# Transformer layer on eight cores: order of W_o's remainders, of the quotients and of two key tiles' sums in the attention loop

### Which function is being tuned?

```python
def _ternary_dequant(w):                      # groups of 128 inputs
    scale = clip(mean(abs(wg), -1), 1e-8)
    wn = wg / scale
    return where(wn > 0.5, 1, where(wn < -0.5, -1, 0)) * scale
q, k, v = (split_heads(x @ _ternary_dequant(w).T) for w in (w_q, w_k, w_v))
q, k = _apply_rope(q), _apply_rope(k)
probs = softmax(where(causal, -inf, q @ k.T * 32 ** -0.5))
x = layernorm(x + (probs @ v) @ _ternary_dequant(w_o).T)
fuse = silu(x @ w_gate * s_gate) * (x @ w_up * s_up)
x = layernorm(x + fuse @ w_down * s_down)
```

### What was edited?

W_o's remainders: magnitude and remainder of blocks 1, 2 and 3 move from two places ahead of the sum to six ahead (block 1) or three ahead (blocks 2 and 3). The quotient of the group in front: each step on VectorE moves one place ahead, the division two places; ScalarE rounds it behind tile 11 instead of 15, GpSimd takes the rest at 12 instead of 15 (13 in the last group). DIRECT goes from 12 to 14: TensorE adds up tiles 14 and 15 of each of the first three groups, VectorE adds tiles 12 and 13 too.

```diff
 SUM_AT = {5: 0, 11: 1, NJ + 12: 2, 2 * NJ + 12: 3}
-ABS_AT, SIGN_AT, QUANT_AT, HIGH_AT, LOW_AT = ({e + later: n for e, n in SUM_AT.items()}
-                                              for later in (-2, -1, 1, 7, 8))
+SIGN_AT, QUANT_AT, HIGH_AT, LOW_AT = ({e + later: n for e, n in SUM_AT.items()} for later in (-1, 1, 7, 8))
+ABS_AT = {3: 0, 5: 1, NJ + 9: 2, 2 * NJ + 9: 3}
...
-DIRECT = NJ - 4
+DIRECT = NJ - 2
...
                 g, i = divmod(e, NJ)
-                if g and i == (13 if e >= LAST else 15):
+                if g and i == 12:
                     low(g - 1)
...
-                if g and i == 15:
+                if g and i == 11:
                     high(g - 1)
...
-                if g and i == 5:
+                if g and i == 4:
                     if g == G - 1:
                         dve.wait_ge(moved_out, 1)
                     turn_sums(moved[:, 1, :] if g == G - 1 else ps_y[:, (g - 1) % 2, 1, :], g, all_blocks)
+                if g and i == 5:
+                    invert_turned(g, all_blocks)
                 if g and i == 6:
-                    invert_turned(g, all_blocks)
+                    spread(g, all_blocks)
                 if g and i == 7:
-                    spread(g, all_blocks)
-                if g and i == 9:
                     divide(g - 1)
```

### Where does the old version spend its time?

How to read it: one execution, slowest core, us unless ns; L and a number is a source line. 1 busy time by engine, 2 the same in 40 slices (tenths; PEclk the granted TensorE clock), 3 DMA queues, 4 the chain that set the end, 5 groups by cost and what they waited for, 6 DMA issues and landing times.

```text
span 268.4 us, 5572 instructions; the slowest of 8 cores (264.0 to 268.4 us)
## 1 busy us (share of the span) xinstructions
PE 256.4 (96%) x2125; PEld 213.4 (80%) x2125; DVE 201.5 (75%) x306; ACT 136.5 (51%) x228; POOL 133.7 (50%) x122
## 2 busy tenths in 40 slices
PE   7999999999999999999999999999899999999990
PEld 5777777888887888778787878878788889999990
DVE  2795878989986899976579989999796566621165
ACT  4579783156625222322138666767667456323324
POOL 3249677699953579997601344161431114532311
PEclk9999999999889999999999999999999999999998
DMA  6974699678099995489998999999700000000002
GB/s 160 308 237 127 219 367 244 262 302 295 29 279 266 297 241 219 172 215 338 331 303 280 321 325 342 337 320 336 300 5 2 0 2 1 2 0 0 5 0 78
DMA packets 18251, 52.82 MB, mean 197 GB/s; under 512 B 2000, under 2 KB 2512, under 8 KB 16080
## 3 DMA queue, kind: packets, MB, share of 16 engines
q1 hardware_dynamic: 18224, 52.46, 61.4%
HBM read 33.58 MB, written 18.87 MB: 195 GB/s over the span
## 4 chain that ended last, share of the span: by engine, by line
PE 78%; DVE 9%; POOL 5%; issue 4%; ACT 2%; DMA 1%; POOLq 0%; DVEq 0%; ACTq 0%
PE ps L459 32%; PE ps L1321 11%; PE ps L502 6%; PE ps L438 5%; DVE at_acc L1529 4%; PE ps L1333 4%; PE ps L1210 4%; PE ps L1158 3%; PE ps L1154 3%; PE ps L1276 2%; PE ps L519 1%; DMA v_all<-w_t 1%; DVE at_acc L1524 1%; PE ps L444 1%; DVE q_stack L1618 1%
## 5 line engine op out<-in xcount | busy, mean ns | idle before, releaser
L1449 ACT ACTIVATE at_probs<-ps 128x1024 f32<-128x1024 f32 (+9 forms) x48 | 36.1, 790 | 16.8 <-PE ps L1170 10.2
L1529 DVE TENSOR_TENSOR at_acc<-at_probs,at_acc 128x896 f32<-128x896 f32 (+9 forms) x38 | 37.1, 976 | 3.3 <-ACT at_probs L1449 0.6
L373 POOL TENSOR_TENSOR pj_rotated<-pj_rotated,pj_turned 128x512 f32<-128x512 f32 (+1 forms) x20 | 24.8, 1239 | 5.9 <-DVE pj_turned L747 5.1
L459 PE MATMUL ps<-wv_hi,xt_hi 128*128 128x512 f32 x64 | 27.2, 455 | 0.0
L459 PE MATMUL ps<-xt_hi,wk_hi 128*128 128x512 f32 x64 | 25.9, 404 | 0.0
L620 ACT ACTIVATE pj_k_hi<-pj_rotated 128x512 fp32r<-128x512 f32 x16 | 10.1, 630 | 30.7 <-POOL pj_rotated L373 28.8
L502 PE MATMUL ps<-pj_q_diag,pj_k_hi 128*128 128x256 f32 (+8 forms) x96 | 25.3, 348 | 0.2
L459 PE MATMUL ps<-xt_hi,wk_lo 128*128 128x512 f32 x64 | 25.2, 394 | 0.0
L459 PE MATMUL ps<-xt_lo,wk_hi 128*128 128x512 f32 x64 | 25.1, 393 | 0.0
L345 POOL TENSOR_TENSOR v_all<-v_all,pj_run_max 128x512 f32<-128x512 f32 x11 | 15.9, 1448 | 16.8 <-DVE v_all L706 16.7
L1683 DVE SCALAR_TENSOR_TENSOR v_all<-ps,s_gu,v_all 128x256 f32<-128x256 f32 x15 | 7.2, 483 | 22.4 <-PE ps L1321 19.2
(11 more groups left out here) (217 smaller groups left out, 653.3 us busy)
## 6 DMA issues: line engine op xcount, KB each, us to landing
parts<-pj_k_hi SPq DMA_DIRECT2D x32, 256.0 KB, 6.0
xt_hi<-parts SPq DMA_DIRECT2D x5, 1024.0 KB, 11.1
xt_lo<-parts SPq DMA_DIRECT2D x5, 1024.0 KB, 11.9
parts<-pj_run_max SPq DMA_DIRECT2D x1, 4096.0 KB, 21.2
parts<-pj_k_lo SPq DMA_DIRECT2D x16, 256.0 KB, 5.5
v_all<-w_t SPq DMA_DIRECT2D x12, 256.0 KB, 5.8
wk_lo<-parts SPq DMA_DIRECT2D x3, 1024.0 KB, 12.4
wk_hi<-parts SPq DMA_DIRECT2D x3, 1024.0 KB, 14.6
```

Source lines behind the costliest of these rows:

```text
L373: nc.gpsimd.tensor_tensor(rotated[:, u % 3, 0:w], rotated[:, u % 3, 0:w], turned[:, u % 2, 0:w], ALU.add).then_inc(rope_done, 1)
L459: last = nc.tensor.matmul(to, lhs, rhs, start=(k == 0 and n == 0), stop=(k == KC - 1 and n == 2))
L1449: nc.scalar.activation(to, here, ACT.Exp, scale=SCALE).then_inc(exp_done, 1)
L1529: nc.vector.tensor_tensor(a, p, a, ALU.add).then_inc(added, 1)
```

### What were the times without the change?

| what | value |
|---|---|
| median of 3 runs | 268.51 us (268.21 to 295.99) |
| the profiled execution's own time | 270.26 us |
| its span on the slowest core | 268.4 us (cores: 264.0 to 268.4) |
| granted TensorE clock, cores | 0.986 to 0.996 |
| busy: TensorE, weight loads | 256.4 us (96%), 213.4 us (80%) |
| busy: VectorE, ScalarE, GpSimd | 201.5 us (75%), 136.5 us (51%), 133.7 us (50%) |

### What did the forecast say?

TensorE was taken as the limit from 145 to 205 us. Waits 0.7 us plus dropped products 0.36 us less 0.25 us of new waits gave 0.8 us faster: 267.7 us, range 266.5 to 269.3.

### Did it help?

Change in run time: +0.41%.

The changed kernel takes 268.80 us (median of 20 runs, lowest 267.81), the kernel before 267.73 us in the same rounds. The ratio is 1.0041, 95% interval [1.0026, 1.0055]: 1.1 us slower, small but clear of zero. The forecast was 0.8 us faster.

A forecast was written before the change was run, and what follows sets the result against it.

The forecast's parts named there:

- VectorE's idle time read as slack: Attention groups one and two: VectorE's idle 1.0 and 1.6 us nearly fills up with the two additions per group.
- the term of 0.25 us: Attention loop: a quarter of a microsecond comes back in new short waits as VectorE nearly fills up.
- The size of the additions: VectorE, two more additions per group (256 and 192 elements): at most 1.1 us, by their width nearer 0.6 us.
- The two old waits: TensorE's waits for W_o's second-block remainder (0.4 us) and the quotient (0.3 us) should both go: 0.7 us.
- The products with ones: TensorE drops those for tiles 12 and 13 in three groups: eight per group, 0.12 us each group, together 0.36 us.
- ScalarE and the rounding: ScalarE's earlier rounding of y will wait for the quotient; exponentials behind it have about a microsecond in hand.
- its low part: The second rounding and its low part end before the output products need them, and gain nothing.
- The way to the other side: VectorE becomes the limit, delaying quotient, rounding, exponentials and scores: three groups cost 0.6 us each less 0.7 us, some 269.6 us.

### Why was the prediction wrong?

**The main cause.** The changed kernel is 1.1 us slower (ratio 1.0041) because VectorE adds two more key tiles per group in a loop where it had almost no slack. Setting DIRECT to 14 alone in the kernel before gave ratio 1.0041 (0.96 us on the medians); the changed kernel with DIRECT back at 12 gave 1.0001; the kernel before with VectorE's two additions per group put on top, TensorE's work untouched, gave 1.0059 (1.25 us, of which part is a stop of TensorE's that no wait explains); and the changed kernel with these additions cut to four elements gave 0.9979.

**Where the limit lies.** The forecast named TensorE as the limit, 15.71 of 16.00 us busy, with VectorE at 15.03. That was half of it: before the change TensorE was idle for 0.9 us of the attention loop's 62.2 us on core 3, and VectorE was within 0.6 us of being the limit too. Before the change the exponentials waited only for scores; after it they wait 6.4 us for additions (core 3), and TensorE waits 2.3 us for VectorE's mask and sums and for one exponential.

**The step that failed: VectorE's idle time read as slack.** The forecast took the 1.0 and 1.6 us in which VectorE was idle in groups one and two as room for the new additions, and booked 0.25 us for what would not fit. Most of that idle time is not room. Every addition waits for the one before it, since both write the same sum, and 0.09 us pass between two of them. In the whole attention loop on core 3 VectorE was idle for 3.7 us before the change and for 3.1 us after it, and 3.1 us on all eight cores after it: 0.6 us was the room. VectorE's busy time rose by 2.2 us, so 1.6 us came out as time on that core. In the forecast's sum that is the term of 0.25 us. The idle time had shown it before: from 143 to 201 us the waits for others that ended it add up to 0.7 us, while 3.7 us of it were idle (58.00 less 54.34 busy).

**The size of the additions.** The forecast put the two at 0.6 us per group, by their width; by the width of the two that it read them from (384 and 320 elements in 1.15 us) that would be 0.73 us. Undisturbed they took 0.42 and 0.35 us, 0.77 us per group, and VectorE's busy time rose by 0.7 us per group. One of the six took 1.25 us beside a product of GpSimd's, which brings their sum to 3.2 us. So this term was a little small and is not what failed. An addition of four elements took 0.16 us in the run that cut them short, so 0.16 us of the 0.42 us doesn't hang on the width. The Trainium skill (VectorE: DVE Perf Modes, "The TRN2 errata — SBUF-src ops pay a fixed extra latency per instruction") gives (N+151)/0.96 ns for a float32 addition, by which 256, 192 and four elements take an estimated 424, 357 and 161 ns; the trace agrees, with 0.42, 0.35 and 0.16 us.

**The two old waits.** The forecast said that the 0.4 us for W_o's second remainder and the 0.3 us for the quotient would go. Both went wherever remainder and quotient both stood earlier. The time did not follow: with the new orders and DIRECT at 12 the kernel was level with the one before, ratio 1.0001, though its interval, [0.9973, 1.0028], just reaches the 0.7 us. The attention loop of that kernel was not shorter but 0.5 us longer at the median (63.0 us). There TensorE stood still for 0.9 to 1.7 us, on all eight cores, between two products with ones of tile 15 in group one, where no semaphore is waited for. Before the change this stop took 0.2 to 0.5 us on three cores of eight, and another, at a value product of group two, 0.5 to 0.8 us on three. The forecast's own view of TensorE's waits held both, as its two longest lines, and the forecast passed over them. So a stop at least as long as the waits stood behind their place once they were gone, and took their gain. What makes the stop is open (see the last section).

**The products with ones.** The forecast put the eight dropped products per group at 0.12 us. The count was wrong: each tile's four products run as eight in the trace, so sixteen go per group, and in the chain of waits before they take 0.20 to 0.24 us, some 0.65 us in three groups instead of 0.36 us. The gain shows where it is made: with DIRECT at 14 alone the score product behind the first group's dropped products starts 0.19 us earlier on core 3. It doesn't last, as TensorE's busy time in the loop is 61.3 us before and 61.2 us after, and it is a quarter of the 0.77 us per group that it put on VectorE.

**ScalarE and the rounding.** The forecast let the early rounding wait for the quotient, harmlessly. It didn't even wait: the 2.2 us of such waits on core 3 vanished. With the quotient put back to its old places and DIRECT at 14, the attention loop took 64.3 us against 63.6 us; the early quotient is worth something where VectorE is late. The forecast also said that its low part gains nothing at the output products. That holds only while VectorE keeps up: with DIRECT at 14 alone TensorE waited 0.6 us for it there.

**The way to the other side.** It was named: VectorE becomes the limit, the next group's exponentials start late, 269.6 us, which is 1.1 us over its starting point. The first half of its path was right and the middle was not: the quotient was not late and ScalarE did not stand at the rounding. The additions themselves held up the exponentials' buffers, the mask and the sums. That its 1.1 us is also what was measured is partly luck, since it took off 0.7 us for two waits whose end, by themselves, moved nothing that could be measured.

### What carries over to other kernels?

Before moving work to an engine that is "94% busy", look at what ends its idle time: gaps of under 0.1 us between operations that depend on each other are part of the work, not room. The room is the idle time less those gaps: some 0.7 us here, where the busy share promised 3.7 us. Price a narrow VectorE operation by its fixed part and its width, and look at single durations, as one operation held up by GpSimd (1.25 us instead of 0.35 us) spoils a mean of three. And when a wait on the busiest engine is to be removed, the gain is only up to the next thing that stops it; taking both waits away alone moved the time by nothing that could be measured here.

### What did the runs show of the hardware?

**TensorE stops with nothing to wait for.** The rows are the time order of TensorE in the changed kernel with DIRECT back at 12, core 3 (start, us, engine, line):

```profile
169.88 0.23 PE L1217 MATMUL ps<-at_probs,ones 128*32 128x16 f32 x4
171.03 0.21 PE L1217 MATMUL ps<-at_probs,ones 128*32 128x16 f32 x2 [0.93 <-issue]
```

The stop sits at the same product in that kernel on all cores and lasts 0.9 to 1.7 us. A 16 KB packet of the instruction queue starts ahead of it. The DMA view of that kernel, core 3, 168.50 to 168.75 us (packets, MB, share):

```profile
q8 instruction: 1, 0.02, 22.6%
```

It starts between 168.50 and 168.75 us on core 3 (TensorE goes on at 171.03), 169.25 and 169.50 on core 5 (172.36), 170.50 and 170.75 on core 1 (173.02), and in the kernel before between 172.75 and 173.00 on core 0 (175.22). TensorE goes on some 2.2 to 3.1 us after the packet's start in all four. A packet ahead of a stop proves little, as ten or eleven of that queue start within the loop on every core, with a stop or without. But in the kernel before, this one starts 31.2 to 31.4 us after the first score product on the three cores with the stop and 30.7 to 31.1 us after it on the five without. Both fit instructions that come late to a stretch of dozens of very short products; no run tested it. With VectorE's additions on top of the kernel before, the stop is there on all eight cores (0.5 to 1.0 us). With DIRECT at 13 a 0.7 us stop stands elsewhere, at L1170 behind group two, on four cores (0.2 us on a fifth), and with DIRECT at 14 no kernel has one at that product. The Trainium skill (Runtime: NRT & Kernel Launch, "Instruction fetch mechanics") says that instructions are refilled in 16 KiB blocks and that this is mostly hidden; the packet's size in the trace agrees, and that it stays hidden here is not what these stops suggest.

**VectorE and GpSimd in each other's way.** Ahead of group two in the kernel before, VectorE's wide addition (L1524) started 0.15 us ahead of GpSimd's product, took 1.16 us, and the copy of 64 elements behind it took 1.28 us. Core 3, in order of time:

```profile
172.52 1.16 DVE L1524 TENSOR_TENSOR at_acc<-at_probs 128x960 f32<-128x960 f32 x1
172.67 2.15 POOL L1074 TENSOR_TENSOR at_w_abs<-at_w_abs,at_w_sign 128x512 f32<-128x512 f32 x1 [4.02 <-DVE at_w_abs L1536]
173.59 1.28 DVE L1526 COPY at_acc<-at_probs 128x64 f32<-128x64 f32 x1
```

After the change the GpSimd product came first:

```profile
173.30 1.29 POOL L1074 TENSOR_TENSOR at_w_abs<-at_w_abs,at_w_sign 128x512 f32<-128x512 f32 x1 [3.62 <-DVE at_w_abs L1536]
173.34 2.27 DVE L1524 TENSOR_TENSOR at_acc<-at_probs 128x960 f32<-128x960 f32 x1
175.53 0.18 DVE L1526 COPY at_acc<-at_probs 128x64 f32<-128x64 f32 x1
```

The one that starts second pays: GpSimd 0.9 us (2.15 against 1.29 us), VectorE's wide addition 1.1 us (2.27 against 1.16 us), its copy 1.1 us (1.28 against 0.18 us). For VectorE this pair takes the same, 2.44 and 2.45 us, so the collision here only moves from one operation to the next. Over the whole loop such stretching takes at most an estimated 13 us of VectorE's time on core 3, before and after nearly alike (12.6 and 13.0 us): the sum of what its operations took beyond the shortest of the same shape in these traces. The Trainium skill (SBUF — State Buffer, "SBUF: two separate sides") says that whichever of the two starts first, a GpSimd operation or one of VectorE's with two inputs in SBUF or in a two-port mode, holds a shared pair of ports for its whole instruction, and that the other is blocked meanwhile; the trace agrees.
